# Unread matmuls in four gaps of TensorE, between the first expert layer and the first scores of a cross-attention

**Profile.** How to read it: one execution, slowest core, us unless ns; L and a number is a source line. 1 busy time by engine, 2 the same in 40 slices (tenths; PEclk the granted TensorE clock), 3 DMA queues, 4 the chain that set the end, 5 groups by cost and what they waited for, 6 DMA issues and landing times. The chain is left out here.

```text
span 1319.4 us, 22164 instructions
## 1 busy us (share of the span) xinstructions
PE 1183.6 (90%) x6698; PEld 1022.8 (78%) x6699; DVE 906.3 (69%) x1569; ACT 759.2 (58%) x1434; POOL 505.4 (38%) x450
## 2 busy tenths in 40 slices
PE   6996499999985999999999999999955899999995
PEld 4566488888874788878887888788845899999995
DVE  5674476667644888768876887588747577676763
ACT  2112266666643688658864886477712566666663
POOL 0000122222233557436743675196501244444342
PEclk9995599999996999999999999999987899999998
DMA  8501476766733224313331432044147622222221
GB/s 294 221 0 65 173 260 237 244 219 242 233 103 100 65 64 100 77 39 90 97 81 32 95 98 62 3 97 100 45 165 279 212 32 40 34 38 36 36 36 24
DMA packets 50045, 147.38 MB, mean 112 GB/s; under 512 B 6496, under 2 KB 26720, under 8 KB 41792
## 3 DMA queue, kind: packets, MB, share of 16 engines
q1 hardware_dynamic: 39232, 129.54, 31.7%
q0 software_dynamic: 9792, 16.52, 6.4%
q10 hardware_dynamic: 960, 0.53, 0.1%
HBM read 97.42 MB, written 14.55 MB: 85 GB/s over the span
## 5 line engine op out<-in xcount | busy, mean ns | idle before, releaser
L1617 POOL TENSOR_TENSOR p_Pr<-p_Pr,p_den 128x1024 f32<-128x1024 f32 x128 | 242.5, 1894 | 238.1 <-DVE p_den L1494 238.0
L786 PE MATMUL ps<-e_Ws,e_xT 128*128 128x342 f32 (+1 forms) x1488 | 309.0, 357 | 3.4 <-DVE e_xT L925 3.4
L786 PEld LDWEIGHTS ps<-e_Ws,e_xT 128*128 128x128 f32 x1488 | 250.2, 192 | 24.2 <-issue 4.1
L1393 ACT CAST p_Ph<-ps 128x512 fp32r<-128x512 f32 x256 | 138.1, 591 | 77.0 <-PE ps L1248 76.4
L1502 DVE TENSOR_TENSOR p_Pl<-ps,p_Ph 128x512 fp32r<-128x512 f32 x256 | 163.9, 682 | 22.9 <-ACT p_Ph L1393 22.8
L1489 DVE TENSOR_REDUCE p_nmax<-ps 128x1 f32<-128x1024 f32 x128 | 154.6, 1208 | 13.2 <-PE ps L1239 13.2
L931 DVE TENSOR_TENSOR e_act<-e_act,ps 128x342 f32<-128x342 f32 (+1 forms) x124 | 71.5, 576 | 118.9 <-PE ps L786 113.6
L1383 ACT ACTIVATE p_Pr<-ps,p_nmax 128x1024 f32<-128x1024 f32 x128 | 144.1, 1126 | 14.8 <-DVE p_nmax L1489 14.4
L1239 PE MATMUL ps<-p_K,p_Q 128*128 128x512 f32 x512 | 144.8, 404 | 4.0 <-DMA p_Q<-p_qHL 4.0
L920 DVE TENSOR_TENSOR e_Ws<-W_all,e_Ws 128x684 fp32r<-128x684 f32 x156 | 132.1, 868 | 16.2 <-ACT e_Ws L854 16.1
L1248 PE MATMUL ps<-const,p_Pr 128*128 128x128 f32 x1024 | 136.3, 276 | 7.1 <-DVE p_Pl L1502 4.0
(11 more groups left out here) (214 smaller groups left out, 1986.9 us busy)
## 6 DMA issues: line engine op xcount, KB each, us to landing
Z<-in_We SPq DMA_DIRECT2D x24, 1024.0 KB, 5.3
e_W<-in_We SPq DMA_DIRECT2D x22, 1024.0 KB, 5.8
W_all<-in_We SPq DMA_DIRECT2D x8, 2136.0 KB, 14.9
p_K<-p_kHL SPq DMA_DIRECT2D x60, 256.0 KB, 4.3
p_Q<-p_qHL SPq DMA_DIRECT2D x60, 256.0 KB, 4.0
W_down<-in_We SPq DMA_DIRECT2D x1, 8192.0 KB, 24.1
p_kv<-p_hold SPq DMA_DIRECT2D x6, 512.0 KB, 5.7
X<-in_x SPq DMA_DIRECT2D x1, 2048.0 KB, 12.5
```

The lines of the kernel that those rows point to most:

```text
L786: mm = pe.matmul(out, lhs(i, k), rhs(j, k), start=start and m == 0, stop=stop and m == len(parts) - 1)
L1393: act.copy(Ph[(t // 2) % 2][:, 4 * g:4 * g + 4, (t % 2) * P:(t % 2 + 1) * P], ps[:, BTA + g, :].rearrange("p (c q) -> p c q", q=P)).then_i ...
L1617: pool.tensor_tensor(Pr[t % 3][:], Pr[t % 3][:], den[:, t:t + 1].broadcast_to([P, KEYS]), ALU.mult).then_inc(s_norm, 1)
```

**Starting point.**

- time, median of 3 runs: 1322.1 us (1318.65 to 1322.57)
- the profiled execution's own time: 1321.86 us
- its span: 1319.4 us
- PE busy, share of the span: 1183.6 us, 90%
- DVE busy: 906.3 us, 69%
- ACT busy: 759.2 us, 58%
- POOL busy: 505.4 us, 38%

**Reference program.**

```python
x = x + tanh(g_xattn[0]) * retention(layernorm(x), ctx, ctx)
x = x + tanh(g_ffn[0])   * experts_top1(layernorm(x))          # 8 experts, 256 -> 1024 -> 256
x = x + tanh(g_xattn[1]) * attention(ctx, layernorm(x))        # 8 heads of 64, 512 queries, 1024 keys
x = x + tanh(g_ffn[1])   * experts_top2(layernorm(x))

def attention(media, latents):
    xn = layer_norm(media, w_media, b_media)
    zn = layer_norm(latents, w_lat, b_lat)
    q = heads(zn @ Wq)
    kv_in = concat([xn, zn], axis=1)
    k, v = heads(kv_in @ Wk), heads(kv_in @ Wv)
    out = softmax(q * DH**-0.5 @ k.T) @ v
    return merge(out) @ Wout
```

**Patch.** TensorE gets 65 more matmuls of 512 columns, on operands that are in SBUF already: 34 at the end of the first expert layer's block, 13 after the turns of the media rows, 12 after the turns of the latent rows and 6 between the second and the third projection. They wait for nothing and signal nothing. Nothing reads what they write before it is overwritten.

```diff
+FILL = (34, 13, 12, 6)
...
                     product_D(units - 1, (units - 1) % 4, slots - 1)
+                    if layer == 0:
+                        for _ in range(FILL[0]):
+                            pe.matmul(ps[:, 0, :], xT[0][:, 0, 0, :], Ws[0][:, 0, 0:512], start=True, stop=True)
...
+                    def fill(n, bank):
+                        for _ in range(n):
+                            pe.matmul(ps[:, bank, :], W[:, 0, 0, 0, 0:P], W[:, 0, 0, 0, :], start=True, stop=True)
+
                     turn_kv(0)
                     turn_kv(1)
+                    fill(FILL[1], BO)
                     project(0, 0)
                     for c in range(3):
                         values(0, c)
                     turn_kv(2)
                     turn_kv(3)
+                    fill(FILL[2], 0)
                     project(0, 1)
+                    fill(FILL[3], 0)
                     project(0, 2)
```

**Outcome.** New time over old: 0.9962, so close to no change.

| | before | after |
|---|---|---|
| time, median of 6 runs | 1322.24 us | 1316.51 us |
| lowest and highest | 1318.65, 1323.29 | 1313.71, 1319.95 |
| time of the profiled execution | 1321.86 us | 1313.71 us |
| its span | 1319.4 us | 1311.9 us |
| PE busy | 1183.6 us | 1192.2 us |

The ratio is 0.9962 with a 95% interval of 0.9948 to 0.9976. That is 5.0 us less, between 3.2 and 6.9 (0.0038 of 1322.24, and the ends likewise). PE (TensorE) is busy for longer and the kernel is shorter.

The account below looks back on a forecast made before the run. TensorE sets the pace from 392.7 to 431 us through a chain with four waits and slow work after the long ones. Full clock gives 5.8 us, less 0.9 for the meeting: net 4.9, 1317.2 us, between 1313.8 and 1321.0.

Parts of the forecast that it names:

- five stretches of slow work: TensorE, 392.7 to 431 us: first turns 0.5 us, two projections 1.3 each, 18 matmuls 1.3, 12 matmuls 1.4; sum 5.8.
- the meeting of all engines: Between first fill and first turn: may need more than the 1.1 us left behind the fill; 0.9 us taken off.
- the fills fit their gaps: In TensorE's four waits, fills last at most 8.4, 3.2, 3.0 and 1.5 us, below each gap.
- the fast rate: Matmuls in the fills: six starts in 1.49 us, or 0.25 us each, with the clock near 1.00.
- the last term: The 12 matmuls of 4.49 us, ahead of the first scores, give 1.4 us at full clock.
- the earlier start is kept to the end: Behind the filled stretch: PE is busy 20.00 of 20 us (460 to 480), so the gain stays.
- the doubtful one: First fill, 392.6 to about 400.8 us: all engines must meet before the first turn, at 401.91 before the change.
- The rival forecast: Meeting takes 4.2 us from TensorE's arrival, turn 3.1 us late, later fills 5 us more: 1330 us; slower has 0.07.

**Why the prediction was right, and where it missed.**

The prediction was 1317.2 us, faster by 4.9; the measured median is 1316.51 us, and the ratio of 0.9962 (0.9948 to 0.9976) is 5.0 us less. The main cause is TensorE's clock between the expert layer and the first scores. Before the change TensorE waited there four times, for 9.26, 3.82, 3.67 and 2.09 us. The granted clock fell to its lower level (means of 0.50 to 0.73 in six of the eight stretches of 5 us from 390 to 430), and work behind each wait, on which the other engines wait in turn, ran slowly. With the waits filled by matmuls that nobody reads, the granted clock was 1.00 from 380 to 430 us, and the stretch from the last expert product to the first scores took 35.46 us instead of 40.90. With the same 65 matmuls at 8 columns instead of 512 it took 40.76 us and the kernel gained nothing (ratio 1.0007, 0.9995 to 1.0019).

The forecast summed what five stretches of slow work would give back, 5.8 us, and took off 0.9 us for the meeting of all engines between the expert block and the attention block. Here are its steps, by the distance between the starts of the pieces in the two traces. A turn transposes rows on TensorE: the first turn stands for the eight 128x128 transposes of media rows, the second turn for the eight of latent rows.

| step | forecast gain | before | after | gain |
|---|---|---|---|---|
| last expert product to the first turn | -0.9 us | 11.25 us | 11.31 us | -0.06 us |
| first turn to the first projection | 0.5 us | 5.76 us | 5.30 us | 0.46 us |
| first projection (6 matmuls) | 1.3 us | 2.73 us | 1.49 us | 1.24 us |
| the 18 matmuls behind it | 1.3 us | 5.61 us | 4.09 us | 1.52 us |
| second turn to the second projection | 0 | 4.71 us | 5.03 us | -0.32 us |
| second projection to the third | 1.3 us | 5.02 us | 3.77 us | 1.25 us |
| third projection (6 matmuls) | 0 | 1.49 us | 1.51 us | -0.02 us |
| the 12 matmuls up to the scores | 1.4 us | 4.33 us | 2.96 us | 1.37 us |
| sum | 4.9 us | 40.90 us | 35.46 us | 5.44 us |

- That the low clock is the price, and that the fills fit their gaps: shown. The fills lasted 8.09, 3.23, 2.98 and 1.55 us, each less than its wait. The five terms came to 5.84 us against 5.8 forecast. Their side before the change is the very trace that the forecast was read from, so this agreement tests the fast rate, not how often a wait is followed by the low clock. With the first fill alone the 12 matmuls ahead of the scores took 2.88 us with no fill near them, so the last term, 1.37 us, is not there in every execution. The Trainium skill, "TensorE: Matmul & The Clock Gate", Part 1, "What's actually happening", puts it as "the default state is throttled, and activity releases the throttle". The trace with the last three fills alone agrees: PE was idle for 9.26 us up to 398.14, the clock was 0.50 from 395 to 400 us, 0.72 in the next 5 us, where PE was busy throughout, and then 1.00.
- That the meeting of the engines would cost 0.9 us, because TensorE comes to it late: mis-sized. It cost 0.06 us. With 51 matmuls instead of 34 in the first gap the first turn came 0.30 us behind the last of them, so 34, ending 1.58 us ahead of the turn, left enough. The 4.2 us between GpSimd's last work and the turn do not begin again when TensorE arrives. Even the 0.06 us is GpSimd's: its last operation took 2.41 us after the change and 2.35 before, and the turn came 4.20 us behind its end in both.
- A term was missing: the wait from the second turn to the second projection grew by 0.32 us. VectorE's second subtraction in that chain took 1.01 us after the change and 0.69 before. GpSimd's additions of rows ran until 415.26 us, over that operation (it started at 412.97); before, they had ended at 418.58, ahead of it (419.97). The six traces agree with this: the subtraction took 0.90, 0.98 and 1.01 us in the three where those additions were still running (the last three fills alone, 51 matmuls in the first gap, and all four fills), and 0.69 in the three where they had ended. No run changed that overlap alone, so it stays a likely cause and not a shown one.
- That the earlier start is kept to the end because PE is busy behind it: true only in part in the profiled execution. It was 9.29 us ahead of the profile before at the first scores and 7.6 us at the first output projection of batch 0 (546.4 against 554.0), 7.5 at the end. The forecast rested this on PE being busy for 20.00 of the 20 us from 460 to 480, which lies behind the loss. Most of the loss is in one place, the fourth projection and what follows it. PE's timeline there, before:

```profile
441.95 1.66 PE L1181 MATMUL ps<-p_kv,W_att 128*128 128x512 f32 x6 [2.07 <-DVE p_kHL L1459]
443.44 1.04 PE L1248 MATMUL ps<-const,p_Pr 128*128 128x128 f32 x8
444.23 1.18 PE L1239 MATMUL ps<-p_K,p_Q 128*128 128x512 f32 x4
445.59 1.16 PE L1248 MATMUL ps<-const,p_Pr 128*128 128x128 f32 x8 [0.18 <-DVE p_Pl L1502]
```

and after:

```profile
432.80 2.44 PE L1187 MATMUL ps<-p_kv,W_att 128*128 128x512 f32 x6 [2.08 <-DVE p_kHL L1472]
435.03 1.91 PE L1254 MATMUL ps<-const,p_Pr 128*128 128x128 f32 x8
436.59 1.28 PE L1245 MATMUL ps<-p_K,p_Q 128*128 128x512 f32 x4
437.71 1.29 PE L1254 MATMUL ps<-const,p_Pr 128*128 128x128 f32 x8
```

From the first to the last of these rows it is 3.64 us before and 4.91 after, 1.27 us given back. The wait ahead is the same, 2.07 and 2.08 us; only the clock is another (1.00 from 440 to 450 us before, 0.83 from 430 to 440 after).

- That 4.9 and 5.0 us lie so close is in part luck. The 0.9 us that were taken off were not needed for the meeting; in the traces they stood in for the 0.32 us at the second projection and for what was lost behind the first scores.
- That the first fill could be the doubtful one: it is also the one worth least. With it alone the kernel was 0.7 us faster by a ratio whose interval allows no change at all (0.9984 to 1.0006); with the three others alone it was 3.8 us faster. The longest wait, 9.26 us, has only eight short transposes behind it, whose slowness costs 0.46 us. Behind the three shorter waits 24, 6 and 12 matmuls of 512 columns ran slowly.

The rival forecast, slower at 1330 us, asked that the first turn start 4.2 us behind TensorE's arrival at the meeting. With 51 matmuls, where TensorE did come last, it started 0.30 us behind.

**What to carry to other kernels.**

Here an idle time of TensorE was priced by what stood behind it at the low clock and on the chain, not by its length. To find the price, compare the length of the same matmul group behind a wait and far from one, and sum the differences. Matmuls of 512 columns on resident operands, in fills a little shorter than the waits, brought that sum back (5.44 us of the stretch); as many of 8 columns brought 0.14. At a meeting of engines, work of the one that comes early is free until the others would let it go: 34 matmuls cost 0.06 us there, 51 cost 2.64. A deliberately longer fill shows where that point lies.

**What the runs showed that was not expected.**

- PE may look busy and still have the low clock. With fills of 8 columns its records were busy 4.51 of the 5.00 us from 400 to 405, and the granted clock was 0.50 there and in the 5 us after. It had fallen from 1.00 to 0.50 by 394.50 us, while the first of these fills was still running.
- The clock may fall behind a wait instead of in it. Before the change it was still 1.00 from 425 to 427 us, where the third projection ran in 1.65 us right behind the wait of 2.09, and 0.50 from 428 to 430, in the midst of the 12 matmuls that took 4.49.
- A short wait may or may not be followed by the low clock. Before the fourth projection PE waits 2.07 or 2.08 us in all six kernels' traces. The six matmuls behind it took 1.66 us before the change, 2.44 after it, 2.75 with the first fill alone, 2.76 with the last three alone, 1.65 with 8 columns and 1.66 with 51 matmuls in the first gap. The Trainium skill, "TensorE: Matmul & The Clock Gate", Part 1, "What's actually happening", says that the window in which the chip watches TensorE's activity is "free-running", so that where a change of the clock falls depends on the run. The six lengths fit that, but no run here varied it alone.
- Single traces wander by as much as this change is worth. The last expert product, ahead of any edit, started at 390.66, 386.81, 388.94, 386.89, 388.93 and 389.88 us in the six traces. The profile with the first fill alone has a span of 1320.1 us and the one with the last three 1312.8, though their times differ by 3.2 us in the medians.
